# Expert results of the first two batches: gathered plainly into a ring of four rows and added by VectorE

## The diff under test

The gathers GZ no longer add. They write to one of four rows of a ring, `zrow`, and GpSimd no longer waits for the load of `first_half`, but for the addition that used this row of the ring four gathers before. A new unit of VectorE, ZA, waits for that load (at the first row of a batch), for the gather and for the addition before, and adds the row to `first_half`. The store SZ waits for the additions. The orders of half 1 are new on all engines; of them the beginnings are shown, and the ends of VectorE's, and all of SyncE's.

```diff
     "tensor": """
-        UT:0 UT:1 VV:0 VV:1 QK:0 UT:2 UT:3 QR:0 VV:2 VV:3 QR:1 GA:0 QK:1 VV:4 VV:5 GA:1 VV:6 KT:0 VV:7 AT:0 KT:1
+        UT:0 UT:1 VV:0 QR:0 VV:1 UT:2 VV:2 UT:3 QK:0 VV:3 GA:0 QK:1 VV:4 QR:1 VV:5 VV:6 KT:0 GA:1 VV:7 AT:0 KT:1
...
     "vector": """
-        UT:0 UT:1 XB:0 VV:0 UT:2 VV:1 UT:3 RS:0 QC:0 HA:0 VV:2 HB:0 VV:3 RS:1 VV:4 QC:1 HA:1 VV:5 HB:1 VV:6 VV:7
...
-        OO:15 YF:10 YS:11 YS:12 YF:11 YS:13 YF:12 YS:14 YS:15 YF:13 YF:14 YF:15
+        ZA:0 UT:0 UT:1 ZA:1 XB:0 VV:0 ZA:2 VV:1 RS:0 UT:2 VV:2 UT:3 QC:0 HA:0 VV:3 HB:0 QC:1 ZA:3 VV:4 RS:1 HA:1
...
+        OO:11 YF:7 ZA:27 ZA:28 OO:12 YS:8 OO:13 ZA:29 YS:9 ZA:30 YF:8 YS:10 YF:9 OO:14 ZA:31 OO:15 YF:10 YS:11
+        YS:12 YF:11 YS:13 YF:12 YS:14 YS:15 YF:13 YF:14 YF:15
     """,
     "gpsimd": """
-        GZ0:0 GZ0:1 GZ0:2 GZ1:0 GZ1:1 GX0:0 GZ0:3 GX0:1 GZ0:4 GX1:0 GZ1:2 GX1:1 GX0:2 GX0:3 GZ1:3 GZ0:5 GZ0:6
...
+        GZ0:0 GZ1:0 GZ0:1 GX0:0 GZ1:1 GZ0:2 GZ1:2 GX1:0 GX0:1 GX0:2 GZ0:3 GX1:1 GZ1:3 GX1:2 GX0:3 GZ0:4 GX0:4
...
     "sync": """
-        LU:0 LZ:0 LX:0 LX:1 LU:1 LZ:1 SZ:0 SZ:1 SX:0 SX:1 SZ:2 SX:2 SZ:3 SX:3
+        LU:0 LZ:0 LX:0 LX:1 LZ:1 LU:1 SZ:0 SX:0 SX:1 SZ:1 SZ:2 SX:2 SZ:3 SX:3
     """,
...
         if half:
+            zrow = sb("expert_rows", [P, 4, DIM])
+            z_added = sem("rows_added")
...
                 elif kind == "SZ":
                     b, rows_of = n // 2, slice(n % 2 * 4, n % 2 * 4 + 4)
-                    for t in range(4 * n, 4 * n + 4):
-                        sp.wait_ge(*all_added("z", t))
+                    sp.wait_ge(z_added, TOPK * (4 * n + 4))
                     sp.dma_start(out_b[b][:, rows_of, :], zx[:, b, rows_of, :]).then_inc(z_stored, 16)
...
                 elif kind in ("GZ0", "GZ1"):
-                    if kind == "GZ0" and n % TPB == 0:
-                        pool.wait_ge(z_in[n // TPB], 16)
-                    add_rows(zx[:, n // TPB, n % TPB, :], n, int(kind[2]), n, "z")
+                    k = int(kind[2])
+                    m = TOPK * n + k
+                    if m >= 4:
+                        pool.wait_ge(z_added, m - 3)
+                    nc.gpsimd.indirect_dma_start(out=zrow[:, m % 4, :], out_offset=None, in_=scr["ys"], in_offset=index(k, n),
+                                                 bounds_check=SLOTS - 1).then_inc(added["z"][m % 4], 16)
...
+                elif kind == "ZA":
+                    t = n // TOPK
+                    rows_of = zx[:, t // TPB, t % TPB, :]
+                    if t % TPB == 0:
+                        dve.wait_ge(z_in[t // TPB], 16)
+                    hold(dve, v_held, added["z"][n % 4], 16 * (n // 4 + 1))
+                    if n % TOPK:
+                        hold(dve, v_held, z_added, n)
+                    tt(rows_of, rows_of, zrow[:, n % 4, :], ALU.add).then_inc(z_added, 1)
```

More of the change, by code:

```diff
@@ L925 @@
     "tensor": """
-        UT:0 UT:1 VV:0 VV:1 QK:0 UT:2 UT:3 QR:0 VV:2 VV:3 QR:1 GA:0 QK:1 VV:4 VV:5 GA:1 VV:6 KT:0 VV:7 AT:0 KT:1
[L927 to L930, removed]
+        UT:0 UT:1 VV:0 QR:0 VV:1 UT:2 VV:2 UT:3 QK:0 VV:3 GA:0 QK:1 VV:4 QR:1 VV:5 VV:6 KT:0 GA:1 VV:7 AT:0 KT:1
+        GA:2 GA:3 LK:0 AT:1 GA:4 OO:0 OO:1 OO:2 GA:5 GA:6 GA:7 UT:4 UT:5 OO:3 OO:4 YY:0 YY:1 UT:6 QR:2 VV:8 VV:9
+        UT:7 QK:2 YY:2 GA:8 OO:5 VV:10 OO:6 QR:3 VV:11 OO:7 QK:3 VV:12 VV:13 VV:14 GA:9 GA:10 AT:2 VV:15 KT:2
+        YY:3 GA:11 KT:3 AT:3 YY:4 YY:5 LK:1 YY:6 OO:8 OO:9 YY:7 OO:10 GA:12 OO:11 OO:12 OO:13 YY:8 GA:13 GA:14
+        YY:9 YY:10 OO:14 GA:15 OO:15 YY:11 YY:12 YY:13 YY:14 YY:15
     """,
     "scalar": """
-        UR:0 UR:1 UT:0 UR:2 UT:1 UR:3 UT:2 UT:3 QK:0 QR:0 VV:0 VV:1 QR:1 GA:0 VV:2 QK:1 VV:3 UR:4 VV:4 VV:5 GA:1
-        KT:0 VV:6 KT:1 VV:7 GA:2 LK:0 GA:3 UR:5 GA:4 UR:6 GA:5 UT:4 GA:6 UT:5 GA:7 UR:7 UT:6 VV:8 GA:8 QK:2 UT:7
-        QR:2 VV:9 QK:3 VV:10 QR:3 GA:9 GA:10 VV:11 VV:12 VV:13 KT:2 VV:14 VV:15 KT:3 LK:1 GA:11 GA:12 GA:13 GA:14
+        UR:0 UR:1 UT:0 UT:1 UR:2 UR:3 QR:0 VV:0 UT:2 UT:3 VV:1 QK:0 VV:2 GA:0 QK:1 VV:3 QR:1 VV:4 UR:4 GA:1 KT:0
+        VV:5 VV:6 VV:7 KT:1 GA:2 LK:0 UR:5 GA:3 GA:4 GA:5 UT:4 UT:5 UR:6 GA:6 GA:7 UT:6 QR:2 UR:7 UT:7 QK:2 GA:8
+        QR:3 VV:8 VV:9 VV:10 QK:3 GA:9 VV:11 GA:10 KT:2 VV:12 VV:13 VV:14 GA:11 VV:15 KT:3 LK:1 GA:12 GA:13 GA:14
         GA:15
@@ L938 @@
     "vector": """
-        UT:0 UT:1 XB:0 VV:0 UT:2 VV:1 UT:3 RS:0 QC:0 HA:0 VV:2 HB:0 VV:3 RS:1 VV:4 QC:1 HA:1 VV:5 HB:1 VV:6 VV:7
-        XB:1 AT:0 AT:1 OO:0 OO:1 OO:2 OO:3 YS:0 UT:4 YS:1 UT:5 YF:0 YF:1 OO:4 VV:8 UT:6 VV:9 OO:5 VV:10 UT:7 QC:2
-        YS:2 RS:2 HA:2 VV:11 YF:2 HB:2 VV:12 OO:6 OO:7 RS:3 VV:13 QC:3 HA:3 HB:3 VV:14 YS:3 VV:15 AT:2 YF:3 YS:4
-        YS:5 YF:4 YS:6 YF:5 YS:7 YF:6 AT:3 OO:8 YF:7 OO:9 OO:10 OO:11 YS:8 OO:12 YS:9 YF:8 YS:10 YF:9 OO:13 OO:14
-        OO:15 YF:10 YS:11 YS:12 YF:11 YS:13 YF:12 YS:14 YS:15 YF:13 YF:14 YF:15
+        ZA:0 UT:0 UT:1 ZA:1 XB:0 VV:0 ZA:2 VV:1 RS:0 UT:2 VV:2 UT:3 QC:0 HA:0 VV:3 HB:0 QC:1 ZA:3 VV:4 RS:1 HA:1
@@ new lines @@
+        HB:1 VV:5 VV:6 VV:7 ZA:4 ZA:5 ZA:6 AT:0 ZA:7 ZA:8 AT:1 XB:1 ZA:9 OO:0 OO:1 ZA:10 ZA:11 ZA:12 OO:2 ZA:13
+        OO:3 UT:4 OO:4 UT:5 ZA:14 YS:0 YS:1 UT:6 VV:8 ZA:15 YF:0 ZA:16 YF:1 ZA:17 VV:9 YS:2 ZA:18 UT:7 RS:2 YF:2
+        VV:10 QC:2 OO:5 HA:2 ZA:19 OO:6 VV:11 OO:7 ZA:20 ZA:21 VV:12 RS:3 HB:2 VV:13 QC:3 HA:3 HB:3 VV:14 ZA:22
+        YS:3 VV:15 AT:2 ZA:23 ZA:24 YS:4 AT:3 YS:5 YF:3 ZA:25 YF:4 YS:6 YF:5 YF:6 OO:8 ZA:26 YS:7 OO:9 OO:10
+        OO:11 YF:7 ZA:27 ZA:28 OO:12 YS:8 OO:13 ZA:29 YS:9 ZA:30 YF:8 YS:10 YF:9 OO:14 ZA:31 OO:15 YF:10 YS:11
@@ L944 @@
+        YS:12 YF:11 YS:13 YF:12 YS:14 YS:15 YF:13 YF:14 YF:15
     """,
     "gpsimd": """
-        GZ0:0 GZ0:1 GZ0:2 GZ1:0 GZ1:1 GX0:0 GZ0:3 GX0:1 GZ0:4 GX1:0 GZ1:2 GX1:1 GX0:2 GX0:3 GZ1:3 GZ0:5 GZ0:6
-        GX0:4 GZ1:4 GZ1:5 GX1:2 GX1:3 GX0:5 GX0:6 GX1:4 GX1:5 GZ0:7 GX0:7 YS:0 YS:1 GX0:8 GX1:6 GX1:7 GZ0:8 GZ1:6
-        GZ0:9 GZ1:7 YS:2 GX1:8 GZ1:8 GX0:9 GX0:10 GX0:11 GZ1:9 GX0:12 GX1:9 GZ0:10 YS:3 GZ0:11 GX0:13 GZ0:12
-        GZ1:10 YS:4 YS:5 GZ1:11 YS:6 GZ1:12 YS:7 GZ0:13 GX1:10 GX1:11 GZ0:14 GX1:12 GX1:13 GZ1:13 YS:8 GX0:14
@@ L950 @@
-        YS:9 GX0:15 YS:10 GZ1:14 GX1:14 GZ0:15 YS:11 YS:12 GX1:15 YS:13 GZ1:15 YS:14 YS:15
+        GZ0:0 GZ1:0 GZ0:1 GX0:0 GZ1:1 GZ0:2 GZ1:2 GX1:0 GX0:1 GX0:2 GZ0:3 GX1:1 GZ1:3 GX1:2 GX0:3 GZ0:4 GX0:4
+        GZ1:4 GZ0:5 GX1:3 GZ1:5 GZ0:6 GX0:5 GX1:4 GZ1:6 GZ0:7 GZ1:7 GX0:6 GX0:7 GZ0:8 YS:0 GZ1:8 YS:1 GZ0:9 GX1:5
+        GX0:8 GX0:9 YS:2 GZ1:9 GZ0:10 GZ1:10 GX1:6 GX1:7 GZ0:11 GZ1:11 GZ0:12 GZ1:12 GX1:8 GX0:10 YS:3 GX0:11
+        GX0:12 GZ0:13 GZ1:13 GX1:9 YS:4 YS:5 YS:6 GX1:10 GX1:11 GX0:13 GX0:14 YS:7 GZ0:14 GZ1:14 GZ0:15 GZ1:15
@@ L951 @@
+        GX1:12 GX0:15 YS:8 YS:9 GX1:13 YS:10 GX1:14 YS:11 YS:12 GX1:15 YS:13 YS:14 YS:15
     """,
     "sync": """
-        LU:0 LZ:0 LX:0 LX:1 LU:1 LZ:1 SZ:0 SZ:1 SX:0 SX:1 SZ:2 SX:2 SZ:3 SX:3
+        LU:0 LZ:0 LX:0 LX:1 LZ:1 LU:1 SZ:0 SX:0 SX:1 SZ:1 SZ:2 SX:2 SZ:3 SX:3
     """,
```

## The computation

```python
xn = _layernorm(x, axis=-1)
x = x + _L1_attn_ref(xn, ...) + _L1_ffn_ref(xn, ...)

def _L1_ffn_ref(x, ...):
    scores = softmax(xf @ Wg.T)
    expert_weights, expert_indices = jax.lax.top_k(scores, 2)
    gates = (one_hot(expert_indices, 8) * normalized(expert_weights)[..., None]).sum(axis=1)
    y_e = ...                                   # every expert's result for every token
    y = jnp.einsum('te,ted->td', gates, y_e)    # two of eight are not zero
```

## Where the time went without the edit

| | us |
|---|---|
| median of 3 runs | 1167.86 (1167.35 to 1170.59) |
| the profiled execution | 1166.91, its span 1165.1 |
| TensorE (PE) busy | 1072.8 (92%) |
| VectorE (DVE) busy | 772.9 (66%) |
| ScalarE (ACT) busy | 391.9 (34%) |
| GpSimd (POOL) busy | 412.4 (35%) |

### Profiler output for the unedited kernel

One profiled execution on the slowest core, in us unless ns is written; L12 is line 12 of the kernel. 1 busy time (PEld: TensorE's weight loads), 2 busy tenths in 40 slices (PEclk: granted clock), 3 DMA queues, 4 the chain that ended last, 5 costly groups with the idle time before them and its releaser, 6 DMA issues. The chain is left out here.

```text
span 1165.1 us, 21170 instructions
## 1 busy us (share of the span) xinstructions
PE 1072.8 (92%) x6370; PEld 924.6 (79%) x6371; DVE 772.9 (66%) x1716; ACT 391.9 (34%) x769; POOL 412.4 (35%) x392
## 2 busy tenths in 40 slices
PE   5999999999999994599994899999999979899997
PEld 4899999999999983478763788888888868777875
DVE  5688787887888572665744567677667757662735
ACT  2635554463545431332210222222222222342310
POOL 2836544472645330037654000000000000078875
PEclk9999999999999995699997899999999999999999
DMA  9355664675466347326583615152454241275554
GB/s 264 101 189 164 177 193 140 191 170 193 153 157 186 131 133 207 96 64 177 159 290 119 243 55 185 45 184 71 168 179 155 81 173 51 64 162 91 83 113 96
DMA packets 110077, 170.40 MB, mean 146 GB/s; under 512 B 16944, under 2 KB 89264, under 8 KB 108848
## 3 DMA queue, kind: packets, MB, share of 16 engines
q1 hardware_dynamic: 95408, 122.19, 35.0%
q0 software_dynamic: 14592, 47.23, 13.8%
HBM read 98.24 MB, written 71.14 MB: 145 GB/s over the span
## 5 line engine op out<-in xcount | busy, mean ns | idle before, releaser
L1728 PE MATMUL wide<-expert_ring,xsT 128*128 x852 | 231.8, 408 | 14.1 <-issue 7.9
L1728 PEld LDWEIGHTS wide<-expert_ring,xsT 128*128 128x128 f32 x852 | 152.6, 191 | 43.9 <-issue 17.0
L1794 ACT ACTIVATE gsT<-bank 128x512 fp32r<-128x512 f32 x71 | 42.5, 598 | 263.8 <-PE bank L1747 263.8
L1728 PEld LDWEIGHTS bank<-expert_ring,gsT 128*128 128x128 f32 x852 | 111.8, 189 | 6.6 <-issue 0.3
L1728 PE MATMUL bank<-expert_ring,gsT 128*128 x852 | 113.8, 282 | 0.1
L1603 POOL DMA_DIRECT2D expert_ring<-experts_scratch x8 | 4.3, 543 | 301.8 <-issue 301.8
L1268 POOL DMA_INDIRECT slot_rows_scratch<-ring,slot x64 | 67.6, 1056 | 97.2 <-DVE slot L1569 68.4
L1848 DVE TENSOR_TENSOR h<-wide,expert_bias 128x512 f32<-128x512 f32 x71 | 49.1, 691 | 72.7 <-PE wide L1728 72.5
L1254 POOL DMA_INDIRECT first_half<-slot_results_scratch,slot x32 | 51.5, 1611 | 91.9 <-DMA first_half<-x_scratch 82.0
L444 POOL TENSOR_TENSOR folded_matrix<-fold,folded_matrix 128x512 fp32r<-128x512 f32 x48 | 63.9, 1339 | 39.8 <-ACT folded_matrix L636 37.0
L1854 DVE TENSOR_TENSOR h<-wide,expert_bias 128x512 f32<-128x512 f32 x71 | 49.1, 692 | 25.1 <-PE wide L1728 23.1
(11 more groups left out here) (289 smaller groups left out, 2395.2 us busy)
## 6 DMA issues: line engine op xcount, KB each, us to landing
experts_scratch<-folded_matrix SPq DMA_DIRECT2D x24, 1024.0 KB, 5.2
expert_ring<-experts_scratch POOLq DMA_DIRECT2D x8, 3072.0 KB, 10.7
raw<-in_expert_weights SPq DMA_DIRECT2D x24, 512.0 KB, 7.5
xs_ring<-slot_rows_scratch SPq DMA_DIRECT2D x71, 128.5 KB, 2.1
slot_results_scratch<-ys_ring SPq DMA_DIRECT2D x71, 128.0 KB, 1.9
slot_rows_scratch<-zeros SPq DMA_DIRECT2D x23, 385.5 KB, 7.5
ring<-xn_scratch SPq DMA_DIRECT2D x32, 257.0 KB, 3.2
xn_scratch<-xb SPq DMA_DIRECT2D x16, 512.0 KB, 7.2
```

The lines of the kernel that those rows point to most:

```text
L1728: ins = mm(o, parts[i], moving, start=(first and q == 0), stop=(last and q == 2))
L1794: return nc.scalar.activation(o, i, ACT.Copy)
```

## On the chip

The edit hardly moved the run time (+0.47%).

Over 19 executions of each, the kernel before took 1169.06 us and the changed one 1174.55 us (medians): a ratio of 1.0047, 95% interval 1.0031 to 1.0063, or 5.5 us more (3.6 to 7.4). The forecast was 4.5 us more. The profiled execution took 1174.72 us, with a span of 1173.0.

The account below looks back on a forecast made before the run. The prediction took TensorE to set the pace in the last stage, the second attention half. Its terms, 4.1 + 0.7 + 0.5 - 0.8 = 4.5 us more, gave 1172.4 us, with a range of 1169.0 to 1176.5.

Parts of the forecast that it names:

- VectorE's list is worked through in order, and TensorE had nothing else: Start of the last stage: ZA:0 stands ahead of UT:0 on VectorE, and TensorE has only two transposes before uT's low part.
- TensorE is full afterwards, so it can't catch up: Last stage after the first product: TensorE's busy share is full up to the tail, so the late start stays.
- 4.1 us for the load and the first addition: Start of the last stage: uT's low part begins at 1021.1 instead of 1017.00, after first_half's load and ZA:0; 4.1 us later.
- 0.7 us for the traffic of an earlier load and the gather: Start of the last stage: load and first gather share the DMA queues with an earlier second load; about +0.7 us.
- 0.5 us for the low clock, because TensorE is idle for longer: Start of the last stage: TensorE, idle for longer, begins again at the low clock; about +0.5 us.
- 0.8 us back from the wait for the rstd: Inside the last stage: TensorE's only wait, on VectorE behind a GpSimd rstd, goes; 0.8 us less.
- The 32 additions vanish beside TensorE: Last stage: 32 additions of about 0.49 us, some 16 us on a VectorE little over half busy, mostly vanish beside TensorE.

## Afterwards

### Why the prediction was right, and which term was too small

The prediction's claim was that the change makes the kernel slower through one place: a new addition at the head of VectorE's list makes it wait for a load, while TensorE needs VectorE's next instruction. That is the main cause, and it is shown. The changed kernel is 5.5 us slower (ratio 1.0047, 1.0031 to 1.0063); with only the first two additions moved behind the first products, everything else of the change kept, the ratio is 1.0006 (0.9988 to 1.0024), and in the trace the last stage is 150.4 us long again, as before, instead of 156.6. The other way round, the kernel before with only a wait for that load ahead of the same instruction became slower by a ratio of 1.0042 (1.0019 to 1.0066). The times are medians of many executions; the readings within the stage come from one traced execution of each kernel.

**VectorE's list is worked through in order, and TensorE had nothing else.** Right. The first addition waited 7.7 us, until 8.4 us after SyncE's first load. Behind it stood VectorE's half of uT, the transposed tokens that the first product reads; ScalarE's half was ready 5.6 us earlier. TensorE waited 6.5 us for it, and its first product moved from 3.05 to 9.44 us after the load.

**TensorE is full afterwards, so it can't catch up.** Right but for 0.8 us. In the traces of all six kernels the products take 136.6 to 137.8 us once the time lost at the low clock is taken out, and the tail behind the last matmul 8.3 us, wherever the first product began. The 137.8 is the kernel before, whose one wait of 0.8 us is in it.

**4.1 us for the load and the first addition.** Right, and the size about so. The wait for the load alone moved the first product by 3.5 us, and the load landed 5.8 us after its issue, as in the forecast. The addition itself took another 0.4 us.

**0.7 us for the traffic of an earlier load and the gather.** Right in kind, but this is the term that was far too small: it measured 2.5 us, what is left of 6.4 when the 3.5 and the 0.4 are taken off. The forecast took the load as the last thing that the first addition waits for. It was the first gather: issued 0.8 us after the load, it landed 7.4 us later, against a median of 3.0 us for all 32, while three loads of 1 MB were on their way (DMA share 1.0 in the stretches meanwhile). The load itself landed after 6.2 us instead of 5.8. With two of the three loads put off the gather took 4.8 us and the first product came at 6.80 us instead of 9.44, which shows that the other loads had held it up. The stage became 2.0 us shorter, a third of the loss. The ratio fell from 1.0047 to 1.0024 (1.0008 to 1.0041), which would be half of it, but the intervals of the two overlap. By the Trainium skill, "DMA: Bandwidth & Descriptors", section "Queues, rings and completion order", each DMA engine takes turns between the queues that have work for it, a packet at a time. The trace agrees in that a gather from GpSimd's queue was slowed by loads on SyncE's; the turns themselves are not seen in it.

**0.5 us for the low clock, because TensorE is idle for longer.** A loss of this kind is in the trace, but its reason is not shown. The granted clock was at 0.50, the lower of its two levels, until 4.6 us after the first product, against 2.5 us before; about half of the difference, 1.0 us, is lost. But in both kernels it had fallen ahead of the first product, in the changed one before VectorE's wait held anything up. And in two kernels whose first product came after the same 3.05 us, the one before and the one with the additions doubled, it rose 2.5 and 6.1 us after it. One trace of each can't tell the longer idle time from this scatter.

**0.8 us back from the wait for the rstd**, a value of the layer norm that GpSimd computes for VectorE. Right in size; the reason is open. The forecast gave this back for quicker gathers and new lists, because the one wait of TensorE hung on GpSimd. That wait is gone in the changed kernel. But it is also gone in the kernel before with the wait for the load alone, where TensorE merely came to that place 4.1 us later while GpSimd was as early as before. The new lists and gathers did relieve VectorE, whose waits for the rstd went from 10.8 us to 0.9 (5.1 with the wait for the load alone). The traces can't tell the two reasons apart, so it may be luck that this term came out.

**The 32 additions vanish beside TensorE.** Right: they took 13.1 us of VectorE, and with the start repaired the stage was as long as before. With the additions doubled, 13.5 us more, TensorE waited for VectorE no more than without them, and the stage grew by 0.6 us, which the later step of the clock accounts for. The timed ratio of that kernel, 1.0021 (1.0003 to 1.0038), doesn't exclude a cost of 1 to 3 us by itself.

The sum, with what was measured: 6.4 us for the later first product, 1.0 for the low clock, 0.8 back from the rstd and 0.4 back within the products, which no idle time of TensorE explains, so 6.2 us in the trace. The forecast had 4.1 + 0.7 = 4.8 for the first of these and 4.5 in all. The two large misses, 1.6 us of waiting and 0.5 of clock, have the same sign; the forecast still lies in the timed 3.6 to 7.4 us.

**Why nothing was gained.** GpSimd spent 35.8 us on the plain gathers instead of 51.5, and they landed after 3.0 us instead of 3.9 (medians). In the stage before, GpSimd was busy for 110 of 143 us, but TensorE had waited behind it only 0.8 us in all, so 15.7 us of relief had nowhere to go. With the start repaired the change breaks even within its interval (ratio 1.0006, 0.9988 to 1.0024).

### What to carry to other kernels

When work with a wait moves to another engine, look first at what stands behind it in that engine's list and who needs that: a wait for a load that cost nothing on an idle engine held the bottleneck's first product back by 3.5 us at the head of a list that it was waiting for, and by 6.4 us together with a gather and the addition itself, while 13 us of busy time in the middle of it cost nothing that the trace shows. Ahead of the first matmul of a stage belong only the instructions that feed it. And price a wait by the latest of the transfers that it covers, at the traffic of that moment: the same gather took 3.0 us in the median, 4.8 beside one load of 1 MB and 7.4 beside three.

### What the runs showed of the hardware

- An accumulating gather of 128 rows of 1 KB took GpSimd 1611 ns and landed after 3.9 us (median); the plain one took 1117 ns and landed after 3.0 us.
- After the same transposes and a first product of the same shape, TensorE's granted clock, which had fallen to 0.50 ahead of the first product in all six traces, rose to 1.00 again 2.5 to 6.1 us after it (2.5, 3.6, 3.9, 4.6, 5.8 and 6.1). The two ends are kernels in which that product came 3.05 us after the load in both, so the wait ahead of it doesn't decide alone; it is a scatter of up to 1.8 us in the time of the stage. The Trainium skill, "TensorE: Matmul & The Clock Gate", section "Part 1: The HAM clock gate (the "warmup" mystery)", says that the number of slow matmuls at the start varies from run to run of one kernel. These traces, of six kernels once each, fit that but can't tell run from kernel.
- The same code ahead of the stage ended between 1011.5 and 1018.2 us in six profiled executions, more than the effect looked for. The comparison within the stage, from its first DMA on, had to carry the readings.
